# The first batch's keys and queries move between SBUF tiles directly, and a raw-weight tile changes its place

**Trace summary.** One profiled execution on the slowest core, in us unless ns is written; L12 is line 12 of the kernel. 1 busy time (PEld: TensorE's weight loads), 2 busy tenths in 40 slices (PEclk: granted clock), 3 DMA queues, 4 the chain that ended last, 5 costly groups with the idle time before them and its releaser, 6 DMA issues.

```text
span 678.2 us, 13111 instructions
## 1 busy us (share of the span) xinstructions
PE 639.3 (94%) x4733; PEld 454.2 (67%) x4733; DVE 414.4 (61%) x764; ACT 530.1 (78%) x852; POOL 154.1 (23%) x177
## 2 busy tenths in 40 slices
PE   5699979999999999899999799999999999999995
PEld 4678722223333323333389799999999999999995
DVE  5778630103434242425878657888888788888766
ACT  4376759999999899899864357698798979897850
POOL 4734360000403010410050400231214212223100
PEclk9799979999999999999999899999999999999999
DMA  8889920948399664933020688677879787885184
GB/s 252 288 281 270 362 76 1 116 63 101 74 208 191 120 86 56 126 78 125 1 71 1 181 236 264 202 230 242 267 217 307 224 276 247 269 255 172 60 257 137
DMA packets 75220, 118.52 MB, mean 175 GB/s; under 512 B 10932, under 2 KB 55944, under 8 KB 73992
## 3 DMA queue, kind: packets, MB, share of 16 engines
q1 hardware_dynamic: 66640, 102.38, 56.2%
q0 software_dynamic: 4416, 13.13, 6.8%
q10 hardware_dynamic: 4088, 2.05, 1.2%
HBM read 86.01 MB, written 31.52 MB: 173 GB/s over the span
## 4 chain that ended last, share of the span: by engine, by line
PE 61%; DVE 13%; ACT 11%; issue 7%; DMA 5%; POOL 1%; SPq 1%; ACTq 0%; POOLq 0%; DVEq 0%
PE pv L1824 19%; PE sc L1790 14%; PE sc L1695 10%; PE pv L1950 5%; PE sc L1950 5%; DVE w_p L1415 3%; ACT h_p L1021 2%; ACT h_f L1018 2%; DVE h_p L1546 2%; ACT w_p L972 2%; DMA b_sb<-in_L_ffn_eb 2%; PE mb L1695 2%; DVE x_sb L1602 2%; ACT w_p L978 1%; PE sc L1747 1%
## 5 line engine op out<-in xcount | busy, mean ns | idle before, releaser
L988 ACT ACTIVATE prob<-sc 128x1024 f32<-128x1024 f32 x172 | 169.2, 1176 | 14.9 <-PE sc L1790 12.7
L1018 ACT ACTIVATE h_f<-sc,b_sb 128x256 f32<-128x256 f32 (+1 forms) x232 | 93.7, 478 | 73.3 <-issue 28.7
L1695 PE MATMUL sc<-xt_p,w_p 128*128 128x256 f32 x1104 | 140.6, 284 | 2.3 <-issue 1.0
L1695 PEld LDWEIGHTS sc<-xt_p,w_p 128*128 128x128 f32 x1104 | 133.4, 190 | 5.2 <-DVE xt_p L1077 3.8
L1790 PEld LDWEIGHTS sc<-q_stack,k_stack 48*128 48x128 f32 x512 | 45.6, 185 | 118.4 <-ACT prob L988 64.5
L1790 PE MATMUL sc<-q_stack,k_stack 48*128 48x512 f32 x512 | 108.1, 479 | 5.6 <-ACT prob L988 3.1
L860 POOL DMA_INDIRECT y_tok<-y_sb,y_row x36 | 57.9, 1608 | 202.4 <-DVE y_sb L1566 197.8
L1021 ACT ACTIVATE h_p<-sc,b_sb 128x256 fp32r<-128x256 f32 (+1 forms) x232 | 95.0, 495 | 0.0
L1546 DVE TENSOR_TENSOR h_p<-h_f,h_p 128x512 fp32r<-128x512 f32 x104 | 70.5, 687 | 39.0 <-ACT h_p L1021 35.8
L1824 PE MATMUL pv<-prob,v 128*17 128x512 f32 x688 | 92.0, 608 | 0.2
L988 ACT ACTIVATE clip<-sc 128x1024 f32<-128x1024 f32 x84 | 87.7, 1178 | 2.1 <-PE sc L1790 2.1
(11 more groups left out here) (271 smaller groups left out, 676.3 us busy)
## 6 DMA issues: line engine op xcount, KB each, us to landing
w_raw<-in_L_ffn_ew SPq DMA_DIRECT2D x42, 1024.0 KB
k_stack<-k_rows SPq DMA_DIRECT2D x36, 256.0 KB, 11.1
k_rows<-stage_p SPq DMA_DIRECT2D x24, 256.0 KB, 4.4
q_stack<-q_rows SPq DMA_DIRECT2D x36, 128.0 KB, 11.7
y_tok<-zero_t POOLq DMA_DIRECT2D x8, 512.0 KB, 22.3
w_raw<-in_L_ffn_sw SPq DMA_DIRECT2D x4, 1024.0 KB
y_all<-y_tok SPq DMA_DIRECT2D x8, 512.0 KB, 8.7
x_in<-slot_x SPq DMA_DIRECT2D x15, 257.0 KB, 2.8
```

Source lines behind the costliest of these rows:

```text
L988: nc.scalar.activation(prob_3[w % 3][u % 2][:, :, :], sc[u % 3][:, :, :], ACT.Exp, scale=SCALE).then_inc(exp_done, 1)
L1018: last = nc.scalar.activation(copy[:, m % len(ms), :], src[:, m % len(ms), :], ACT.Relu, bias=b1_sb[s % 3][:, m:m + 1])
L1695: last = mm(dst, lhs(a, k), rhs(b, k), start=(i == 0), stop=(i == len(todo) - 1))
```

**Old kernel.**

| what | value |
|---|---|
| median of the timed runs | 679.29 us |
| profiled execution, its own time | 680.01 us |
| span of the profiled execution | 678.2 us |
| PE busy | 639.3 us (94%) |
| ScalarE (ACT) busy | 530.1 us (78%) |
| VectorE (DVE) busy | 414.4 us (61%) |
| GpSimd (POOL) busy | 154.1 us (23%) |
| `k_first<-stage_p`, first 125 us | 12 issues of 256 KB, 7.4 us to landing |
| `q_first<-stage_p` | 6 issues of 256 KB, 3.9 us |
| `k_stack<-k_first` | 16 issues of 192 KB, 4.2 us |
| `q_stack<-q_first` | 16 issues of 96 KB, 3.9 us |
| `k_rows<-stage_p` | 24 issues of 256 KB, 4.4 us |

**Reference program.**

```python
def reference(x, ctx_768, g_xattn, g_ffn, ...):
    # x (4, 512, 256), ctx_768 (4, 1024, 192), 16 heads of 16, 8 experts, top 2
    q = (_layernorm(x) @ Wq + bq)          # per head: 4 x 16 x 512 x 16
    k = (ctx_768 @ Wk + bk)                # 4 x 16 x 1024 x 16
    v = (ctx_768 @ Wv + bv)
    attn = softmax(clip(q @ k.T * scale, -CLAMP, CLAMP))
    x = x + tanh(g_xattn[0]) * ((attn @ v) @ Wo + bo)
    h = _layernorm(x)                      # then an RMS norm, a shared MLP and
    ...                                    # a routed MLP (top 2 of 8 experts)
    return x + tanh(g_ffn[0]) * (shared + routed)
```

**Patch.** The stacks of batch 0 are written straight from the staging tiles: each of the 18 transfers that went to `k_first` or `q_first` now goes from 128 partitions of `stage_p` to 16 partitions of `k_stack` or `q_stack`. The 32 loads are gone from the path that runs; they stay, as saves in the other direction, in a branch that this input does not take. `w_raw`, which shared its place with the stacks, now shares it with the V tile of the last batch. The column of ones in that tile is set later by GpSimd, after the raw weights have been read, with a new semaphore `last_ones`, and VectorE waits for `sums_done` before it writes V there. TensorE waits for `stage_out` where it waited for `stack_in`.

```diff
+        k_stack = sb("k_stack", [P, HEADS // 2, NK], F32R, one)
+        q_stack = sb("q_stack", [P, HEADS // 2, NQ], F32R, one)
+        zero_t = sb("zero_t", [P, 4 * D], F32, one)
+        v_sb = [sb(f"v{n}", [P, KT, HEADS, DH + 1], F32, one) for n in range(B - 1)]
         raw = ExitStack()
         w_raw = sb("w_raw", [P, 4, 512], F32, raw)
         raw.close()
-        k_stack = sb("k_stack", [P, HEADS // 2, NK], F32R, one)
-        q_stack = sb("q_stack", [P, HEADS // 2, NQ], F32R, one)
-        zero_t = sb("zero_t", [P, 4 * D], F32, one)
-        v_sb = [sb(f"v{n}", [P, KT, HEADS, DH + 1], F32, one) for n in range(B)]
+        v_sb.append(sb(f"v{B - 1}", [P, KT, HEADS, DH + 1], F32, one))
...
-                rows, first = (q_rows, q_first) if kind == Q else (k_rows, k_first)
+                rows, stack = (q_rows, q_stack) if kind == Q else (k_rows, k_stack)
...
                     for blk, parts in enumerate(PASSES):
                         if parts[kind == Q] == part:
-                            sp.dma_start(first[m, blk].rearrange("d q n -> (d q) n")[:, cols],
+                            at_row = 64 * m + DH * blk
+                            sp.dma_start(stack[at_row:at_row + DH, :, cols].bitcast(F32),
                                          src).then_inc(stage_out[s % DEEP], 16)
...
-            written = max(norm_staged(0, 2)) + 1
-            first = stack_loads(0, 0, stack_in[0]) + stack_loads(0, 1, stack_in[1])
             for s in range(STAGES):
                 write_rows(s)
-                if s == written + 1:
-                    sp.wait_ge(w_split, 4)
-                    for i in range(DEEP):
-                        sp.wait_ge(stage_out[i], outs(i, written))
-                if s > written:
-                    for _ in range(min(3, len(first))):
-                        load(*first.pop(0))
-            for one_load in first:
-                load(*one_load)
...
-            for v in v_sb:
+            for v in v_sb[0:B - 1]:
                 step(nc.gpsimd.memset(v[:, :, :, DH:DH + 1], 1.0))
...
+                if n == 1:
+                    pool.wait_ge(w_split, 4)
+                    pool.wait_ge(sums_done, 2)
+                    nc.gpsimd.memset(v_sb[B - 1][:, :, :, DH:DH + 1], 1.0).then_inc(last_ones, 1)
...
+                if (n, kind, j) == (B - 1, V, 0):
+                    dve.wait_ge(sums_done, 2)
...
+            def first_stacks():
+
+                written = max(norm_staged(0, 2)) + 1
+                for i in range(DEEP):
+                    pe.wait_ge(stage_out[i], outs(i, written))
+
             def pair_scores(u, done):
...
-                if kt == 0:
+                if u == 0:
+                    first_stacks()
+                if kt == 0 and b:
                     pe.wait_ge(stack_in[g // 2], stacks(b))
```

More of the change, by code:

```diff
@@ L299, in flamingo_block @@
         consts_set = sem("consts_set")
+        last_ones = sem("last_ones")
         sums_set = sem("sums_set")
@@ L321, in flamingo_block @@
         slow_stack = sem("slow_stack")
+        slow_saved = sem("slow_saved")
         slow_scores = sem("slow_scores")
@@ L491, in stacks @@
         def stacks(b):
-            return FIRST_STACK + STACK * b
+            return STACK * b
         def post_slot(b, s):
@@ L613, in _ @@
             with sp.If(held < CHECKS):
+                for h in range(2):
+                    for src, dst, _ in stack_loads(0, h, slow_stack):
+                        sp.dma_start(dst, src).then_inc(slow_saved, 16)
+                sp.wait_ge(slow_saved, 2 * FIRST_STACK)
                 pair = 0
@@ L1844, in _ @@
                     pe.wait_ge(consts_set, 1)
+                    pe.wait_ge(last_ones, 1)
                     pe.wait_ge(checks_done, 1)
@@ L1885, in general_attention @@
                             pe.wait_ge(slow_stack, STACK * ((b - 1) * 2 + g // 2 + 1))
-                        else:
-                            pe.wait_ge(stack_in[g // 2], stacks(0))
                         for i in range(2):
```

**Estimate beforehand.** The prediction took the preparation's path up to VectorE's flag as the bound, with TensorE and ScalarE full in attention behind it. Of 2.45 us of ScalarE waits 1.8 us were winnable: 679.3 less 1.8 is 677.5 us, range 675.3 to 680.3 us.

**Effect.** New time over old: 1.0156, so slower.

| | median | range | runs |
|---|---|---|---|
| before, beside it | 680.06 us | 678.62 to 683.15 us | 10 |
| changed kernel | 694.03 us | 686.37 to 698.2 us | 10 |

The ratio is 1.0156 (95% interval 1.0119 to 1.0193): the change makes the kernel about 10.6 us slower. The ratio leaves out the four of the ten changed executions that took over 1.5% longer than the fastest, in a slower state; the two medians of the table include all and differ by 14.0 us.

A forecast was written before the change was run, and what follows sets the result against it.

The forecast's parts named there:

- The path before the flag, which ends the preparation, is what counts.: Preparation, ending when VectorE sets the flag: the change acts there; attention behind it keeps TensorE and ScalarE full.
- ScalarE's waits for the stores of the last batches cost 2.45 us, of which 1.8 us can be had.: Near the preparation's end: staging sets not free stop ScalarE for 1.46 and 0.99 us; staging can begin about 1.8 us earlier.
- Nothing before 74.5 us moves, as TensorE waits there for GpSimd.: Preparation before 74.5 us: no gain there, since TensorE at that point waits for GpSimd's normed rows.
- A microsecond won before the flag comes off the end.: From flag to kernel end: the 1.8 us should reach the flag and come off the total, 679.3 to 677.5 us.
- Bands of 16 partitions fill the DMA engines at 141 GB/s: Direct transfers in the preparation: they write 16 partitions like batch 1's loads, where full DMA engines moved only 141 GB/s.
- So the 4.6 MB take 33 us of engine time, between 16 and 50 us, and at worst ScalarE stalls by 3 to 4 us near 44 us.: First batch's staging: slow query transfers may hold a set past reuse, stalling ScalarE 3 to 4 us; about 681 us.
- The chance of slower was put at 0.16.: Whole kernel: chance 0.16 of slower by over 0.2%, against 0.55 faster by over 0.2% and 0.29 within 0.2%.
- the rival that the query transfers alone are to blame: Only queries direct: ScalarE still stands still over 8 us between 40 and 60 us, time over 686 us; no chance given.

**Why the prediction was wrong.**

The prediction was 677.5 us, 1.8 us faster; the kernel became about 10.6 us slower (ratio 1.0156, interval 1.0119 to 1.0193). The main cause is the shape of the destination: each direct transfer of 256 KB lands on 16 partitions, and with such transfers in flight the DMA engines were full at only 131 to 173 GB/s from 24 to 56 us. The tiles that the transfers read (the staging sets, into which ScalarE and VectorE write keys and queries) came free late, and ScalarE stood still for 18.6 us. With the destination alone changed, 128 partitions in place of 16 (and the first scores reading other rows for it), the rate was 380 to 391 GB/s and the time 679.34 us, as before the change.

Step by step:

- *The path before the flag, which ends the preparation, is what counts.* Right in the main. The flag came 16.3 us later in the changed kernel's profile (105.78 against 89.52 us), and attention behind it took as long as ever; about 2 of that execution's 18.2 us arose in the feed-forward part.
- *ScalarE's waits for the stores of the last batches cost 2.45 us, of which 1.8 us can be had.* Right in mechanism and about right in size. With 128-partition destinations both waits were gone and the flag came 2.4 us earlier, though a new wait of 0.93 us for a query transfer had come in at 42 us.
- *Nothing before 74.5 us moves, as TensorE waits there for GpSimd.* Wrong: the first of the new waits ended at 40.5 us, and GpSimd itself waited 21.2 us for a context load, where its longest such wait had been 2.3 us.
- *A microsecond won before the flag comes off the end.* Not shown, and in doubt. In the run with 128-partition destinations the 2.4 us lasted through attention and shrank to 0.5 us in the feed-forward part, and the measured time was 679.34 us against 679.6 us (ratio 0.9998, interval 0.9976 to 1.002). Even direct transfers at 380 GB/s gave no measurable gain; 1.8 us would lie just outside the interval. What took the time back was not isolated; the profile shows a granted clock of 0.91 from 335 to 350 us there against 1.00 before, as attention gives way to the feed-forward part, but one profile of each does not make it the cause.
- *Bands of 16 partitions fill the DMA engines at 141 GB/s, as the stack loads of the second batch do in the kernel before (120 to 130 us).* Right as a rate, and it was the row that mattered: with the queries alone direct the rate was 117 GB/s, with all 18 transfers 131 to 173. The Trainium skill (SBUF — State Buffer, section on the DMA port swizzle) says that DMA bandwidth follows how many of 16 ports the partitions reach: for 1 MiB, 104 GB/s measured for partitions 0 to 15, 189 for 0 to 31, 196 for 0 to 63 and 328 for all. The runs agree that 16 are slowest, 128 fastest, and 64 no steady gain over 32: 117 GB/s for the queries alone on 16 partitions, 201 to 244 on 32, 167 to 254 on 64, 380 on 128. The sums over several transfers in flight go above the page's figures for one (254 GB/s against 196); there the measurement decides.
- *So the 4.6 MB take 33 us of engine time, between 16 and 50 us, and at worst ScalarE stalls by 3 to 4 us near 44 us.* This is the step that failed. The drain was foreseen, and then kept out of the sum. I had looked only at the staging set of the first query block, as if its transfers began when they were issued. But the keys' 3 MB were still draining: issued from 16.7 to 26 us, they held staging sets until 40.5, 46.1 and 53.5 us, and the queries, issued from 36.6 us on, landed behind them, those of the first block at 60.0 us and the slowest after 24.3 us. ScalarE stood still four times, for 18.6 us in all, where 3 to 4 us was the worst expected. The drain itself was too short in the reckoning: the 18 transfers are 4.7 MB, and they shared the engines with context loads of 768 KB and the next keys' stores; at 50 us, where they were to be done, no query transfer had landed. Nor did stores and loads together take 33 us before: 9.4 MB at 333 GB/s are 28 us. Taking the 2.45 us of late waits, which are gone, from the 18.6 us leaves 16.2 us, which fits the flag's 16.3 us. That it fits to 0.1 us is partly luck: with only the queries direct the same sum (7.45 and 2.47 us of waits, less 2.45) gives 7.5 us, and the flag came 6.1 us later.
- *The chance of slower was put at 0.16.* That followed from the mis-sized stall. The rate and the bytes were known; bytes over rate against the moment of each buffer's reuse would have given the stall.

With only the queries direct and the keys by way of DRAM as before, the kernel took 685.3 us (ratio 1.0097, interval 1.0062 to 1.0132): ScalarE waited 7.45 us for a query transfer. So the rival that the query transfers alone are to blame is half right: they cost 5.7 us by themselves, and the keys in front of them the rest.

Open: the share of the lost time that the lower granted clock during the stall adds (0.50 from 44 to 64 us, where it had been 1.00), the 2 us in the feed-forward part, and why the changed kernel's executions spread over 12 us where those before spread over 5 us. None was tried.

**What to carry to other kernels.**

A detour over DRAM can be the faster way between two SBUF tiles when the direct copy lands on few partitions: half the bytes are moved, but the engines are held longer, and all other transfers with them. Before making such a change, divide the bytes by the rate of a row with the same destination shape, lay that drain on the time axis in the order of issue, together with whatever else is in flight, and compare its end with the first reuse of every buffer that it holds. If the saving is a wait near the end of a stage, check also that the stages behind keep what is won.

**What the runs showed of the hardware.**

- The DMA share of the profile is occupancy, not progress: it was 1.08 at 131 GB/s (changed kernel, 48 to 52 us) and 1.06 at 402 GB/s (before, 40 to 44 us). Only the two columns together show a transfer that is slow by its shape.
- A slow transfer in one queue slows those of another: the loads of the context, issued by ScalarE, landed after 24.6 us in the changed kernel and 9.5 us before, and GpSimd waited 21.2 us for one (2.3 us at most before).
- Copies from SBUF to SBUF on 128 partitions come close to the fastest window here (380 to 391 GB/s against 402).
- 64 destination partitions gave no steady gain over 32: 8% and 26% more in two windows, 23% and 21% less in two others; median landing was 11.7 against 12.9 us (keys) and 8.1 against 9.1 us (queries). With 128 it was 8.3 and 3.9 us.
